# A post-norm decoder layer: the causal softmax weights as 32-bit integers, their low halves and the row maxima split by GpSimd

## The chip, the cores and the metric

The kernel runs on one core of one Trainium2 chip. The metric is device time in microseconds (us), the median of the runs shown. The engines are named as the profile names them: PE (TensorE) multiplies matrices, PEld is its weight load, DVE is VectorE, ACT is ScalarE, POOL is GpSimd, and SP (SyncE) issues nearly all DMAs. Each engine works through its own list in order and waits on semaphores.

## The reference

One decoder layer over x (4, 1024, 512): a causal attention with 16 heads of width 32, a masked attention against a context, a quantised gated feed-forward block, each followed by a sum with its input and a layer norm. The change lies in the first attention only:

```
scores = jnp.einsum('bhqd,bhkd->bhqk', q, k) * (1.0 / np.sqrt(hd)) + bias[None]
attn = jax.nn.softmax(scores, axis=-1)
out = jnp.einsum('bhqk,bhkd->bhqd', attn, v)
...
x = _layernorm(x + _L0_attn_ref(x, ...), axis=-1)
x = _layernorm(x + _L0_xattn_ref(x, ctx_1024, ctx_1024, mask), axis=-1)
x = _layernorm(x + _L0_ffn_ref(x, ...), axis=-1)
```

The bias is a slope per head times the distance, and half of a square is masked: even heads look back, odd heads look ahead.

## The kernel before

The phases run one after the other: preparation (weights and projections, all stored in two fp16 parts), the causal attention ("self"), its output projection, the cross attention, the feed-forward block. `attention_phase` is written once for both attentions, with `causal` choosing between them.

The self phase treats 4 x 16 = 64 heads in 16 batches of 4. A head has 8 units (UH) of 128 rows. Each head passes through two rounds of products:

1. Scores by query (`scores`, L1003): PE multiplies a block of 128 queries by its keys into one of two PSUM tiles `sc`; DVE (`maxima`, L1256) adds the bias strip of the head and takes the row maximum into `qmax`. The unit widths within a head are 1024, 128, 896, 256, 768, 384, 640, 512. PE may run two units ahead of DVE, because there are two tiles.
2. When a head's maxima are complete, PE turns them (`turn_max`, L1011), ACT scales them to an fp16 row `mrow` (`max_row`, L1150), and SP copies this row by DMA into one row of the head's query operand `qa` (`load_max`, L840).
3. Scores by key (`key_scores`, L1039 and L1042): PE multiplies 128 keys by the queries; the extra row of `qa` subtracts the maximum. ACT (`exps`, L1142) takes the exponential into `p32` as fp32. Four `p32` buffers hold a pair of units each, always 1152 columns.
4. POOL (`low`, L1368) subtracts from each pair its bf16 upper half and writes the rest as fp16 into `plo`. PE (`values`, L1068 and L1069) multiplies the upper halves and the rest by the values into the PSUM tiles `ob`.
5. At the end of a head ACT copies the first 33 columns of `ob` (`oraw`, L1197), DVE adds the other 32 columns out of PSUM (`gather`, L1279), takes the reciprocal of the row sum (L1285) and scales the result into `ost` (L1292).

The order is written out by hand as steps: at step t PE does the scores of unit t+19, the key scores of unit t+6 and the values of unit t. DVE runs `gather` at the first step of the next head and `scale` two steps later. POOL does `low` for unit t+5. ACT does the row of maxima ahead of the fifth unit of the head before.

SP's list has one burst in each head: it waits for `row_made`, loads the row of maxima of head n+2 (L840), then for head n+4 six query and key tiles (`load_head`, L830), the bias strip (`load_strip`, L851) and the position row (`load_place`, L846); the values (L836) follow. The strip of head n+4 is waited for by DVE at that head's first `maxima`, the queries and keys by PE at its first `scores`.

Of the kernel before, what the change touches and what calls it, by code (L numbers as in the profile page):

```python
# [43 lines left out]
MAGIC = 12582912.0  # L44
QMAX = 32767.0
EPS = 1e-5
RES = 6


# [558 lines left out]
def attention_phase(nc, c, name, causal, q_dram, k_dram, v_dram, out_dram, mb_dram=None, nm_dram=None, place_dram=None, kept=None, spare=None, following=None, x1_dram=None, moments=None):  # L608
# [13 lines left out]
    with ExitStack() as ctx:  # L622
# [7 lines left out]
        ka = [sb(f"ka{j}", [P, S], F16) for j in range(NQK)]  # L630
        kx = [sb(f"kx{j}", [2 * HD, GT], F16) for j in range(0 if causal else NQK)]
        vh = [sb(f"vh{j}", [P, ST, VW], F16) for j in range(NQK)]
        p32 = [sb(f"p32_{j}", [P, PW], F32) for j in range(NPP)]
        plo = [sb(f"plo{j}", [P, PW], F16) for j in range(NPP)]
        junk = [sb(f"junk{j}", [P, S], BF16) for j in range(2)]
        qmax = [sb(f"qmax{j}", [P, ST], F32) for j in range(2)]
        mrow = [sb(f"mrow{j}", [ST, P], F16) for j in range(NQK)]
        oraw = [sb(f"oraw{j}", [P, ST, HD + 1], F32) for j in range(2)]
        osum = [sb(f"osum{j}", [P, ST, HD], F32) for j in range(2)]
        rden = [sb(f"rden{j}", [P, ST], F32) for j in range(2)]  # L640
        ost = sb("ost", [P, ST, HB * HD], F32)
        sc = [kit.ps(f"{name}_sc{j}", [P, S]) for j in range(2)]
        stp = [kit.ps(f"{name}_st{j}", [P, GT]) for j in range(2)]
        ob = [kit.ps(f"{name}_o{j}", [P, ST // 2, VW]) for j in range(2)]

        qk_in = [sem(f"qk_in{j}") for j in range(NQK)]
        mrow_in = [sem(f"mrow_in{j}") for j in range(NQK)]
# [12 lines left out]

        stood = sem("stood")
        if causal:
            kc = sb("kc", [P, ST], F32)
# [61 lines left out]

        QKS = 96 if causal else 112
        CS = chunks_before(HB * UH) - 1
        KR = 3 * HD + (2 if causal else 1)

        def steps(eng, prologue, step, with_row=None):  # L730

# [54 lines left out]
        def high_of(u):  # L786

            j, b = spot(u)
            return p32[j][:, b:b + width(u)].bitcast(BF16).rearrange("p (q h) -> p q h", h=2)[:, :, 1]

        def lows_of(u):

# [26 lines left out]
        with nc.Block() as block:  # L819

            @block.sync
            def _(sp):
# [15 lines left out]
                def load_max(i, n):  # L838
                    sp.wait_ge(row_made, i * HB + n + 1)
                    sp.dma_start(qa[n % NQK][3 * HD:3 * HD + 1, :].rearrange("o (a c) -> o a c", a=ST),  # L840
                                 mrow[n % NQK][:]).then_inc(mrow_in[n % NQK], 16)

                def load_place(i, n):

# [142 lines left out]
            def _(pe):  # L987
# [33 lines left out]
                def key_scores(i, u):  # L1021
# [1 line left out]
                    n, at, kt = keys_of(u)  # L1023
                    j = n % NQK
                    if at == 0:
                        pe.wait_ge(mrow_in[j], (i + n // NQK + 1) * 16)
# [21 lines left out]
                def values(i, u):  # L1048

                    n, at, kt = keys_of(u)  # L1050
                    if at == 0:
                        pe.wait_ge(v_in[n % NQK], i * 16 + 16)
                        pe.wait_ge(o_read, (i * HB + n) * 2 + 2)
                    pe.wait_ge(expd, i * CS + chunks_by(u) + 2)
                    if on_vector(u):
                        pe.wait_ge(lo_v, i * LV + lows_by(u, True))
# [5 lines left out]
                    for qt in range(a // P, z // P):  # L1062
                        q = slice(qt * P - a, qt * P - a + P)
                        out = ob[qt // 4]
                        first = at == 0 and qt % 4 == 0
                        last_kt = at == max(keys_of(n * UH + k)[1] for k in range(UH)
                                            if query_range(n, keys_of(n * UH + k)[2])[0] <= qt * P < query_range(n, keys_of(n * UH + k)[2])[1])
                        nc.tensor.matmul(out[:, qt % 4, :], high[:, q], vh[n % NQK][:, kt, :], start=first, stop=False, skip_group_check=True)  # L1068
                        mm = nc.tensor.matmul(out[:, qt % 4, 0:HD + 1], rest[:, q], vh[n % NQK][:, kt, 0:HD + 1],  # L1069
                                              start=False, stop=last_kt, skip_group_check=True)  # L1070
                    mm.then_inc(pv_done, 1)
                    return mm
# [33 lines left out]
            def _(act):  # L1106
# [39 lines left out]
                def max_row(i, n, cc):  # L1146

                    act.wait_ge(chunked, i * CS + cc + 1)
                    act.wait_ge(mrow_in[n % NQK], (i + n // NQK) * 16)
                    nc.scalar.mul(mrow[n % NQK][:], stp[cc % 2][0:ST, 0:P], -1.0 / BIG).then_inc(expd, 1)  # L1150
                    act.wait_ge(expd, i * CS + cc + 3)
                    act.sem_inc(row_made, 1)
# [25 lines left out]
                def step(i, t, last):  # L1178
# [12 lines left out]
                    if t % UH == UH - 1:  # L1191
# [2 lines left out]
                        act.wait_ge(pv_done, i * (HB * UH) + t + 1 + PRIME)  # L1194
                        act.wait_ge(o_scaled, head)
                        for j in range(2):
                            nc.scalar.copy(oraw[n % 2][:, 4 * j:4 * j + 4, :], ob[j][:, :, 0:HD + 1]).then_inc(o_half, 1)  # L1197

                SCALED = {2: (0, 1), 3: (2, 3), 4: (4, 5), 5: (6, 7)}
                steps(act, prologue, step)  # L1200
# [6 lines left out]
            def _(dve):  # L1207
# [17 lines left out]
                def bias_columns():  # L1225
# [6 lines left out]
                    nc.vector.tensor_scalar(columns, columns, SM, None, ALU.mult).then_inc(columns_made, 1)  # L1232
# [39 lines left out]
                def gather(i, n):  # L1272

                    head = i * HB + n
                    dve.wait_ge(o_scaled, head)
                    for j in range(2):
                        qs = slice(4 * j, 4 * j + 4)
                        dve.wait_ge(o_half, head * 2 + j + 1)
# [3 lines left out]
                def scale(i, n):  # L1282

                    head, m = i * HB + n, n % HB
                    nc.vector.reciprocal(rden[n % 2][:], oraw[n % 2][:, :, HD]).then_inc(o_recip, 1)  # L1285
                    if not causal:
                        return
                    dve.wait_ge(o_recip, head + 1)
                    dve.wait_ge(o_read, head * 2 + 4)
                    if m == 0:  # L1290
                        dve.wait_ge(o_out, i * 16)
                    nc.vector.tensor_tensor(ost[:, :, m * HD:(m + 1) * HD], osum[n % 2][:],  # L1292
                                            rden[n % 2][:].unsqueeze(2).to_broadcast([P, ST, HD]), ALU.mult).then_inc(o_scaled, 1)

                def prologue():
# [42 lines left out]
            def _(pool):  # L1338
# [23 lines left out]
                def low(i, u):  # L1362
                    if lows_of(u) is None:
                        return
                    pool.wait_ge(expd, i * CS + chunks_by(u) + 2)
                    j, a, z = lows_of(u)
                    high = p32[j][:, a:z].bitcast(BF16).rearrange("p (q h) -> p q h", h=2)[:, :, 1]
                    nc.gpsimd.tensor_tensor(plo[j][:, a:z], p32[j][:, a:z], high, ALU.subtract).then_inc(lo_g, 1)  # L1368

                def prologue():  # L1370
                    if causal:
                        pool.wait_ge(slopes_made, H)
                        pool.wait_ge(ramp_made, 2)
                        for n in BY_POOL:
                            nc.gpsimd.tensor_scalar(strips[:, n, 0:S], ramp[n % 2][:], slopes[:, n:n + 1], 1.0, ALU.mult, ALU.mult).then_inc(strip_made, 1)
                    for u in range(ELEAD - 1):
                        low(0, u)

                def step(i, t, last):
                    if within(last, t + ELEAD - 1):  # L1380
                        low(i, t + ELEAD - 1)

                def add_row(i, t):

# [220 lines left out]
def low_half(t, dt):  # L1605

    return t.bitcast(dt).rearrange("p (n h) -> p n h", h=2)[:, :, 0]
# [812 lines left out]
```

## Time and profile before

| what | value |
|---|---|
| median of 3 runs | 3027.47 us (3025.81 to 3027.73) |
| the profiled execution | 3024.01 us, its span 3022.2 us |
| mean granted TensorE clock | 0.955 |
| busy share of the span | PE 87%, DVE 77%, ACT 62%, POOL 59% |
| first and last row of maxima of the self phase | 384.0 and 959.4 us |

The self phase runs from about 380 to 970 us. Its 64 heads are alike, so that one head read closely tells what the phase does; the heads that the section on rows shows lie between 700 and 711 us. The granted clock is 1.00 throughout from 450 to 900 us.

### The profile page before, as it was taken

To read this page: it belongs to the slowest core of one execution; us is meant where nothing else is said; L and a number is where in the kernel's file an instruction comes from. 1 tells how busy PE (TensorE), PEld (TensorE's weight loads), DVE (VectorE), ACT (ScalarE), POOL (GpSimd) and SP (SyncE) were. 2 spreads that over 40 slices of the span, in tenths; PEclk is the share of its full clock that TensorE was granted. 3 is DMA by queue.
4 is the path that set the end of the run, shared out by engine and by line. 5 is a ranking of instruction groups with operands and counts; after the bars stand their busy time and mean duration, and the time that the engine had idled before them with its cause. 6 is when DMAs were issued, how large, how long until landed. Compare 5 with 4: busy or idle time off the path is not lost. (4 is left out here: it accounts for less than half of the span.)

```text
span 3022.2 us, 76934 instructions
## 1 busy us (share of the span) xinstructions
PE 2632.2 (87%) x24211; PEld 1416.0 (47%) x24211; DVE 2322.1 (77%) x4433; ACT 1871.0 (62%) x3765; POOL 1784.6 (59%) x950
## 2 busy tenths in 40 slices
PE   7999788888887969999999999993999999704999
PEld 4555345555554534555555555551444444301444
DVE  8888778888886777888888888875434467798776
ACT  3444377777776536777777777774333577696333
POOL 3444489999997318999999999995000244300000
PEclk9999899999999989999999999996999999856999
DMA  8999734444444761223233233225544688897432
GB/s 304 334 327 328 242 96 136 128 136 128 131 136 129 258 225 45 52 84 89 79 111 96 79 111 96 79 62 170 186 152 167 213 268 291 282 408 280 135 109 83
DMA packets 327408, 511.12 MB, mean 169 GB/s; under 512 B 40108, under 2 KB 160940, under 8 KB 327288
## 3 DMA queue, kind: packets, MB, share of 16 engines
q1 hardware_dynamic: 323816, 502.94, 50.3%
q0 software_dynamic: 1952, 6.29, 0.6%
q8 instruction: 58, 0.95, 0.1%
q10 hardware_dynamic: 1520, 0.43, 0.1%
q14 instruction: 62, 0.51, 0.0%
HBM read 262.27 MB, written 194.28 MB: 151 GB/s over the span
## 5 line engine op out<-in xcount | busy, mean ns | idle before, releaser
L1368 POOL TENSOR_TENSOR cross_plo<-cross_p 128x2048 f16<-128x2048 f32 (+1 forms) x256 | 859.7, 3389 | 45.7 <-ACT cross_p L1142 45.7
L1256 DVE CUSTOM_DVE_ANT_0 cross_junk<-cross_sc,rows 128x1024 bf16<-128x1024 f32 x512 | 617.7, 1221 | 108.8 <-PE cross_sc L997 99.4
L1142 ACT ACTIVATE cross_p<-cross_st 128x512 f32<-128x512 f32 x1024 | 556.1, 595 | 208.6 <-PE cross_st L1044 208.5
L1368 POOL TENSOR_TENSOR self_plo<-self_p 128x1152 f16<-128x1152 f32 x256 | 547.7, 2156 | 40.0 <-ACT self_p L1142 38.7
L1142 ACT ACTIVATE self_p<-self_st,self_strip 128x512 f32<-128x512 f32 (+3 forms) x768 | 412.7, 583 | 136.1 <-PE self_st L1042 111.9
L1256 DVE CUSTOM_DVE_ANT_0 self_junk<-self_sc,self_strip 128x1024 bf16<-128x1024 f32 (+7 forms) x512 | 375.0, 753 | 76.7 <-PE self_sc L1003 70.9
L1039 PE MATMUL cross_st<-cross_qa,cross_ka 97*128 97x512 f16 x1024 | 395.2, 386 | 3.5 <-DMA cross_qa<-cross_mrow 2.0
L1044 PE MATMUL cross_st<-rows,idbig 128*128 128x512 f16 x1024 | 390.6, 381 | 0.0
L1068 PEld LDWEIGHTS cross_o<-cross_vh,cross_p 128*128 128x128 bf16 x4096 | 270.1, 97 | 77.2 <-issue 22.3
L1068 PE MATMUL cross_o<-cross_vh,cross_p 128*128 128x65 f16 x4096 | 297.5, 191 | 6.0 <-POOL cross_plo L1368 5.6
L1990 POOL TENSOR_SCALAR v_w<-v_w 128x512 f32<-128x512 f32 x96 | 60.1, 626 | 395.0 <-ACT v_w L1967 394.9
L1069 PE MATMUL cross_o<-cross_vh,cross_plo 128*128 128x33 f16 x4096 | 291.0, 179 | 0.0
L1069 PEld LDWEIGHTS cross_o<-cross_vh,cross_plo 128*128 128x128 f16 x4096 | 249.2, 96 | 53.4
L1003 PE MATMUL self_sc<-self_ka,self_qa 96*128 96x512 f16 (+3 forms) x768 | 211.4, 330 | 60.3 <-DVE self_qmax L1256 53.9
L1039 PE MATMUL self_st<-self_qa,self_ka 98*128 98x512 f16 (+3 forms) x768 | 234.1, 333 | 32.3 <-ACT self_p L1142 27.5
L137 PE MATMUL gt_acc<-rows,wg_hi 128*128 128x512 f16 x768 | 228.4, 379 | 0.7 <-DVE rows L124 0.7
L996 PE MATMUL cross_sc<-cross_ka,cross_qa 32*128 32x512 f16 x512 | 200.2, 391 | 21.4 <-DMA cross_kx<-scr_k_hi 12.4
L997 PE MATMUL cross_sc<-cross_kx,cross_qa 32*128 32x512 f16 x512 | 200.2, 391 | 0.0
L1068 PE MATMUL self_o<-self_vh,self_p 128*128 128x65 f16 x2304 | 190.2, 192 | 2.4 <-POOL self_plo L1368 2.4
L1853 DVE TENSOR_REDUCE gt_tmax<-gt_y 128x512 f32 x96 | 65.8, 685 | 160.4 <-ACT gt_y L1818 160.4
L1039 PEld LDWEIGHTS cross_st<-cross_qa,cross_ka 97*128 97x128 f16 x1024 | 99.7, 97 | 189.0 <-ACT cross_p L1142 94.8
L1069 PE MATMUL self_o<-self_vh,self_plo 128*128 128x33 f16 x2304 | 184.0, 179 | 0.0
(277 smaller groups left out, 6021.2 us busy)
## 6 DMA issues: line engine op xcount, KB each, us to landing
self_strip<-self_strips SPq DMA_DIRECT2D x60, 516.0 KB, 3.1
scr_gate<-gt_y SPq DMA_DIRECT2D x96, 256.0 KB, 2.1
v_w<-scr_gate SPq DMA_DIRECT2D x96, 256.0 KB, 4.2
scr_h<-v_w SPq DMA_DIRECT2D x96, 256.0 KB, 4.1
scr_up<-v_y SPq DMA_DIRECT2D x48, 256.0 KB, 4.4
wu_hi<-scr_h SPq DMA_DIRECT2D x24, 512.0 KB, 9.6
wu_lo<-scr_h SPq DMA_DIRECT2D x24, 512.0 KB, 10.3
j_u<-scr_up SPq DMA_DIRECT2D x24, 512.0 KB
```

Of the source, the lines that this page charges most:

```text
L137: mm = nc.tensor.matmul(out, a, b, start=(n == 0), stop=(n == len(terms) - 1))
L996: nc.tensor.matmul(sc[slot % 2][:, 0:GT], qa[j][0:HD, qt * P:(qt + 1) * P], ka[j][0:HD, 0:GT], start=True, stop=True)
L997: nc.tensor.matmul(sc[slot % 2][:, GT:S], qa[j][HD:2 * HD, qt * P:(qt + 1) * P], kx[j][HD:2 * HD, :], start=True, stop=True).then_inc(scor ...
L1003: mm = nc.tensor.matmul(sc[slot % 2][:, k - k0:k - k0 + w], qa[j][0:3 * HD, qt * P:(qt + 1) * P], ka[j][0:3 * HD, k:k + w], start=True, st ...
L1039: mm = nc.tensor.matmul(out[:, 0:w], lhs, qa[j][0:KR, q0:q1], start=True, stop=causal)
L1044: mm = nc.tensor.matmul(out[:, 0:w], c["idbig"][:], nm[kt][:, q0:q1], start=False, stop=True)
L1068: nc.tensor.matmul(out[:, qt % 4, :], high[:, q], vh[n % NQK][:, kt, :], start=first, stop=False, skip_group_check=True)
L1069: mm = nc.tensor.matmul(out[:, qt % 4, 0:HD + 1], rest[:, q], vh[n % NQK][:, kt, 0:HD + 1], start=False, stop=last_kt, skip_group_check=True)
L1142: nc.scalar.activation(p32[j][:, b + q0 - a:b + q1 - a], stp[cc % 2][:, 0:q1 - q0], ACT.Exp, bias=bias, scale=SM).then_inc(expd, 1)
L1256: nc.vector.tensor_tensor_reduce(junk[slot % 2][:, 0:w], sc[slot % 2][:, 0:w], bias, 1.0, -3e38, ALU.add, ALU.max, qmax[n % 2][:, qt:qt + ...
L1368: nc.gpsimd.tensor_tensor(plo[j][:, a:z], p32[j][:, a:z], high, ALU.subtract).then_inc(lo_g, 1)
L1853: nc.vector.tensor_reduce(tmax[:, ds(g * FT + o, 1)], y[o % NY][:], AX.X, ALU.max, apply_absolute_value=True).then_inc(maxed, 1)
```

## The change

Only the causal phase is changed. ACT writes the exponential times 2^26 as a 32-bit integer (the factor is added to the bias columns). The upper 16 bits of such a number are read as fp16 by PE; the lower 16 bits are read by POOL as unsigned 16-bit integers, multiplied by 2^-16 and written as fp16, in one instruction with one input (L1397 after). The two sums are kept apart: `ob` becomes 98 columns wide for a block, ACT copies all 98, and DVE adds them with one TENSOR_TENSOR and one SCALAR_TENSOR_TENSOR out of `oraw`. PE waits for ACT's copies and no longer for DVE's `gather`. The row of maxima is scaled by ACT to fp32 (`mfull`); POOL casts it to fp16 and takes the rest (`split_max`), and two DMAs bring the two rows into `qa`. `begun` is a semaphore that nobody waits for.

```diff
+UNIT = 26
...
+        OW = VW + HD + 1 if causal else VW
+        RW = OW if causal else HD + 1
+        LOW = VW if causal else 0
...
-        KR = 3 * HD + (2 if causal else 1)
+        KR = 3 * HD + (3 if causal else 1)
+        MAX_IN = 32 if causal else 16
...
                     sp.wait_ge(row_made, i * HB + n + 1)
                     sp.dma_start(qa[n % NQK][3 * HD:3 * HD + 1, :].rearrange("o (a c) -> o a c", a=ST),
                                  mrow[n % NQK][:]).then_inc(mrow_in[n % NQK], 16)
+                    if causal:
+                        sp.dma_start(qa[n % NQK][3 * HD + 2:3 * HD + 3, :].rearrange("o (a c) -> o a c", a=ST),
+                                     mlow[n % NQK][:]).then_inc(mrow_in[n % NQK], 16)
...
-                        pe.wait_ge(o_read, (i * HB + n) * 2 + 2)
+                        if causal:
+                            pe.wait_ge(o_half, (i * HB + n) * 2)
+                        else:
+                            pe.wait_ge(o_read, (i * HB + n) * 2 + 2)
...
                     act.wait_ge(chunked, i * CS + cc + 1)
+                    if causal:
+                        act.wait_ge(row_made, i * HB + n - 1 if n > 1 or not isinstance(i, int) or i > 0 else 0)
+                        nc.scalar.mul(mfull[n % 2][:], stp[cc % 2][0:ST, 0:P], -1.0 / BIG).then_inc(expd, 1)
+                        return
...
-                            nc.scalar.copy(oraw[n % 2][:, 4 * j:4 * j + 4, :], ob[j][:, :, 0:HD + 1]).then_inc(o_half, 1)
+                            nc.scalar.copy(oraw[n % 2][:, 4 * j:4 * j + 4, :], ob[j][:, :, 0:RW]).then_inc(o_half, 1)
...
+                    if causal:
+                        raw = oraw[n % 2]
+                        dve.wait_ge(o_half, head * 2 + 2)
+                        nc.vector.tensor_tensor(raw[:, :, 0:HD], raw[:, :, 0:HD], raw[:, :, HD + 1:VW], ALU.add).then_inc(o_read, 1)
+                        dve.wait_ge(o_read, head * 2 + 3)
+                        nc.vector.scalar_tensor_tensor(out=osum[n % 2][:], in0=raw[:, :, 0:HD + 1], scalar=2.0 ** 24, in1=raw[:, :, VW:OW],
+                                                       op0=ALU.mult, op1=ALU.add).then_inc(o_read, 1)
+                        return
...
+                    if causal:
+                        pool.sem_inc(begun, 1)
+                        nc.gpsimd.tensor_scalar(plo[j][:, a:z], low_half(p32[j][:, a:z], U16), 2.0 ** -16, None, ALU.mult).then_inc(lo_g, 1)
+                        return
...
+                def split_max(i, n, cc):
+
+                    pool.wait_ge(expd, i * CS + cc + 3)
+                    pool.wait_ge(mrow_in[n % NQK], (i + n // NQK) * MAX_IN)
+                    pool.sem_inc(begun, 1)
+                    nc.gpsimd.tensor_copy(mrow[n % NQK][:], mfull[n % 2][:]).then_inc(row_high, 1)
+                    pool.wait_ge(row_high, i * HB + n + 1)
+                    nc.gpsimd.tensor_tensor(mlow[n % NQK][:], mfull[n % 2][:], mrow[n % NQK][:], ALU.subtract).then_inc(row_made, 1)
+
+                def late_max(i, u, last):
+                    if causal and u % UH == TURN and within(last, u):
+                        split_max(i, u // UH + 1, turn_before(u))
...
                 def step(i, t, last):
                     if within(last, t + ELEAD - 1):
                         low(i, t + ELEAD - 1)
+                    late_max(i, t + ELEAD, last)
```

POOL at the start of the self phase, before: a strip of bias (`strips`), then one `low` for each pair of units (`plo` from `p32`).

```order
L1375 TENSOR_SCALAR self_strips<-self_ramp0,self_slopes 128x1024
L1368 TENSOR_TENSOR self_plo0<-self_p32_0 128x1152
L1368 TENSOR_TENSOR self_plo1<-self_p32_1 128x1152
L1368 TENSOR_TENSOR self_plo2<-self_p32_2 128x1152
L1368 TENSOR_TENSOR self_plo3<-self_p32_3 128x1152
```

POOL at the same place, after (four pairs make one head).

```order
L1407 TENSOR_SCALAR self_strips<-self_ramp0,self_slopes 128x1024
L1418 CAST self_mrow0<-self_mfull0 8x128
L1420 TENSOR_TENSOR self_mlow0<-self_mfull0,self_mrow0 8x128
L1397 TENSOR_SCALAR self_plo0<-self_p32_0 128x1152
L1397 TENSOR_SCALAR self_plo1<-self_p32_1 128x1152
L1418 CAST self_mrow1<-self_mfull1 8x128
L1420 TENSOR_TENSOR self_mlow1<-self_mfull1,self_mrow1 8x128
L1397 TENSOR_SCALAR self_plo2<-self_p32_2 128x1152
L1397 TENSOR_SCALAR self_plo3<-self_p32_3 128x1152
```

The two parts of the next head's row of maxima now stand in POOL's list behind the second `low` of a head.

SP's burst of one head in the steady part, before.

```order
L830 DMA self_qa<-scr_q_hi 32x1024 x2
L830 DMA self_qa<-scr_q_lo 32x1024
L830 DMA self_ka<-scr_k_hi 32x1024
L830 DMA self_ka<-scr_k_lo 32x1024
L851 DMA self_strip<-self_strips 128x1032
```

Ahead of these five rows stands one DMA (L840) before. After, two stand there:

```order
L848 DMA self_qa<-self_mrow 1x8x128
L851 DMA self_qa<-self_mlow 1x8x128
L838 DMA self_qa<-scr_q_hi 32x1024 x2
L838 DMA self_qa<-scr_q_lo 32x1024
L838 DMA self_ka<-scr_k_hi 32x1024
L862 DMA self_strip<-self_strips 128x1032
```

The burst has one DMA more, between the wait for the row of maxima and the loads of the head four further on.

## Rows read from the trace of the kernel before

**Rows 1.** Stretch, us, PE, PEld, DVE, ACT, POOL busy, clock, DMA, GB/s; line 1150.

```profile
500.00:900.00 400.00, 339.96 (x4666) 209.46 (x4663) 343.62 (x890) 302.89 (x667) 379.97 (x178) 1.00 0.42 131
L1150 ACT ACTIVATE self_mrow<-self_st x65: 250/250/268, 384.0 to 959.4; 8x128 f16<-8x128 f32 x65
```

**Rows 2.** Line 1368, durations min/median/max, and who waited for it.

```profile
L1368 POOL TENSOR_TENSOR self_plo<-self_p x256: 2102/2108/3083, 389.2 to 965.0; 128x1152 f16<-128x1152 f32 x128
...
  PE self_o L1068: 2.4, 2
```

**Rows 3.** Waits from 500 to 900 us: us in total, times, longest; SP's own last.

```profile
PEld self_sc L1003 <- DVE self_qmax L1256: 58.4, 111, 0.9
PE self_sc L1003 <- DVE self_qmax L1256: 36.9, 67, 0.8
SPq L840 <- ACTq L1152: 135.2, 45, 4.0
```

**Rows 4.** DVE in one head: start us, us, engine, line, operation, [idle before].

```profile
701.92 1.09 DVE L1256 CUSTOM_DVE_ANT_0 self_junk<-self_sc,self_strip 128x896 bf16<-128x896 f32 x1 [0.62 <-PE self_sc L1003]
...
702.93 0.48 DVE L1279 TENSOR_TENSOR self_osum<-self_o,self_oraw 128x128 f32<-128x128 f32 x2
703.33 0.41 DVE L1256 CUSTOM_DVE_ANT_0 self_junk<-self_sc,self_strip 128x256 bf16<-128x256 f32 x1
...
705.53 1.54 DVE L1292 TENSOR_TENSOR self_ost<-self_osum,self_rden 128x256 f32<-128x256 f32 x1
...
708.78 1.22 DVE L1256 CUSTOM_DVE_ANT_0 self_junk<-self_sc,self_strip 128x1024 bf16<-128x1024 f32 x1 [0.36 <-PE self_sc L1003]
```

**Rows 5.** Line 1292 over all 64 heads, durations min/median/max in ns.

```profile
L1292 DVE TENSOR_TENSOR self_ost<-self_osum,self_rden x64: 424/1536/1822, 405.6 to 970.0; 128x256 f32<-128x256 f32 x64
```

**Rows 6.** DVE at the start of the phase, while POOL scales the strips: four copies.

```profile
378.38 2.10 DVE L1235 COPY self_strip<-self_strips 128x8 f32<-128x8 f32 x4
```

**Rows 7.** The same head on POOL, ACT, PE and SP.

```profile
700.06 0.25 ACT L1150 ACTIVATE self_mrow<-self_st 8x128 f16<-8x128 f32 x1
700.24 2.11 POOL L1368 TENSOR_TENSOR self_plo<-self_p 128x1152 f16<-128x1152 f32 x1 [0.20 <-ACT self_p L1142]
700.38 0.68 SPq L840 DMA_DIRECT2D self_qa<-self_mrow  x1
701.15 0.55 PE L1003 MATMUL self_sc<-self_ka,self_qa 96*128 96x512 f16 x2
702.23 0.37 SPq L830 DMA_DIRECT2D self_qa<-scr_q_lo  x1
702.44 0.43 ACT L1197 COPY self_oraw<-self_o 128x132 f32<-128x132 f32 x2
702.62 6.42 POOL L1368 TENSOR_TENSOR self_plo<-self_p 128x1152 f16<-128x1152 f32 x3 [0.27 <-ACT self_p L1142]
704.25 0.56 SPq L851 DMA_DIRECT2D self_strip<-self_strips  x1
709.05 0.25 ACT L1150 ACTIVATE self_mrow<-self_st 8x128 f16<-8x128 f32 x1
```

**Rows 8.** DMA issues: times, KB each, median us to landing.

```profile
self_strip<-self_strips SPq DMA_DIRECT2D x60, 516.0 KB, 3.1
```

**Rows 9.** POOL's groups by form: busy us, mean ns of one, idle before.

```profile
L550 POOL TENSOR_TENSOR qk_out<-y,qk_out 128x512 f16<-128x512 f32 x64 | 74.1, 1158 | 146.7 <-DVE qk_out L510 146.7
L1994 POOL TENSOR_SCALAR v_w<-v_w 128x512 f32<-128x512 f32 x96 | 59.0, 615 | 0.0
L1375 POOL TENSOR_SCALAR self_strips<-self_ramp,self_slopes 128x1024 f32<-128x1024 f32 x5 | 5.5, 1127 | 0.1
L1355 POOL TENSOR_SCALAR_AFFINE_SELECT self_tri<-self_tri 128x128 f16<-128x128 f16 x2 | 0.6, 294 | 0.3
```

**Rows 10.** ACT's groups by form, from 500 to 900 us.

```profile
L1142 ACT ACTIVATE self_p<-self_st,self_strip 128x384 f32<-128x384 f32 x90 | 52.1, 579 | 16.4 <-PE self_st L1042 16.4
L1142 ACT ACTIVATE self_p<-self_st,self_strip 128x128 f32<-128x128 f32 x88 | 33.3, 379 | 0.0
```

More of the change, by code:

```diff
@@ L632, in attention_phase @@
         vh = [sb(f"vh{j}", [P, ST, VW], F16) for j in range(NQK)]
-        p32 = [sb(f"p32_{j}", [P, PW], F32) for j in range(NPP)]
+        p32 = [sb(f"p32_{j}", [P, PW], I32 if causal else F32) for j in range(NPP)]
         plo = [sb(f"plo{j}", [P, PW], F16) for j in range(NPP)]
@@ L637, in attention_phase @@
         mrow = [sb(f"mrow{j}", [ST, P], F16) for j in range(NQK)]
-        oraw = [sb(f"oraw{j}", [P, ST, HD + 1], F32) for j in range(2)]
-        osum = [sb(f"osum{j}", [P, ST, HD], F32) for j in range(2)]
+        OW = VW + HD + 1 if causal else VW
+        RW = OW if causal else HD + 1
+        LOW = VW if causal else 0
+        oraw = [sb(f"oraw{j}", [P, ST, RW], F32) for j in range(2)]
+        osum = [sb(f"osum{j}", [P, ST, HD + 1 if causal else HD], F32) for j in range(2)]
         rden = [sb(f"rden{j}", [P, ST], F32) for j in range(2)]
@@ L643, in attention_phase @@
         stp = [kit.ps(f"{name}_st{j}", [P, GT]) for j in range(2)]
-        ob = [kit.ps(f"{name}_o{j}", [P, ST // 2, VW]) for j in range(2)]
+        ob = [kit.ps(f"{name}_o{j}", [P, ST // 2, OW]) for j in range(2)]
         qk_in = [sem(f"qk_in{j}") for j in range(NQK)]
@@ L662, in attention_phase @@
         if causal:
+            mfull = [sb(f"mfull{j}", [ST, P], F32) for j in range(2)]
+            mlow = [sb(f"mlow{j}", [ST, P], F16) for j in range(NQK)]
+            row_high, begun = sem("row_high"), sem("begun")
             kc = sb("kc", [P, ST], F32)
@@ L788, in high_of @@
             j, b = spot(u)
-            return p32[j][:, b:b + width(u)].bitcast(BF16).rearrange("p (q h) -> p q h", h=2)[:, :, 1]
+            return p32[j][:, b:b + width(u)].bitcast(F16 if causal else BF16).rearrange("p (q h) -> p q h", h=2)[:, :, 1]
         def lows_of(u):
@@ L1025, in key_scores @@
                     if at == 0:
-                        pe.wait_ge(mrow_in[j], (i + n // NQK + 1) * 16)
+                        pe.wait_ge(mrow_in[j], (i + n // NQK + 1) * MAX_IN)
                         if causal:
@@ L1067, in values @@
                                             if query_range(n, keys_of(n * UH + k)[2])[0] <= qt * P < query_range(n, keys_of(n * UH + k)[2])[1])
-                        nc.tensor.matmul(out[:, qt % 4, :], high[:, q], vh[n % NQK][:, kt, :], start=first, stop=False, skip_group_check=True)
-                        mm = nc.tensor.matmul(out[:, qt % 4, 0:HD + 1], rest[:, q], vh[n % NQK][:, kt, 0:HD + 1],
+                        nc.tensor.matmul(out[:, qt % 4, 0:VW], high[:, q], vh[n % NQK][:, kt, :], start=first, stop=causal and last_kt,
+                                         skip_group_check=True)
+                        mm = nc.tensor.matmul(out[:, qt % 4, LOW:LOW + HD + 1], rest[:, q], vh[n % NQK][:, kt, 0:HD + 1],
                                               start=False, stop=last_kt, skip_group_check=True)
@@ L1231, in bias_columns @@
                     dve.wait_ge(columns_made, 1)
-                    nc.vector.tensor_scalar(columns, columns, SM, None, ALU.mult).then_inc(columns_made, 1)
+                    nc.vector.tensor_scalar(columns, columns, SM, UNIT * float(np.log(2.0)), ALU.mult, ALU.add).then_inc(columns_made, 1)
                     dve.wait_ge(columns_made, 2)
@@ L1284, in scale @@
                     head, m = i * HB + n, n % HB
-                    nc.vector.reciprocal(rden[n % 2][:], oraw[n % 2][:, :, HD]).then_inc(o_recip, 1)
                     if not causal:
+                        nc.vector.reciprocal(rden[n % 2][:], oraw[n % 2][:, :, HD]).then_inc(o_recip, 1)
                         return
+                    dve.wait_ge(o_read, head * 2 + 4)
+                    nc.vector.reciprocal(rden[n % 2][:], osum[n % 2][:, :, HD]).then_inc(o_recip, 1)
                     dve.wait_ge(o_recip, head + 1)
-                    dve.wait_ge(o_read, head * 2 + 4)
                     if m == 0:
                         dve.wait_ge(o_out, i * 16)
-                    nc.vector.tensor_tensor(ost[:, :, m * HD:(m + 1) * HD], osum[n % 2][:],
+                    nc.vector.tensor_tensor(ost[:, :, m * HD:(m + 1) * HD], osum[n % 2][:, :, 0:HD],
                                             rden[n % 2][:].unsqueeze(2).to_broadcast([P, ST, HD]), ALU.mult).then_inc(o_scaled, 1)
@@ L1375, in prologue @@
                             nc.gpsimd.tensor_scalar(strips[:, n, 0:S], ramp[n % 2][:], slopes[:, n:n + 1], 1.0, ALU.mult, ALU.mult).then_inc(strip_made, 1)
+                        split_max(0, 0, 0)
                     for u in range(ELEAD - 1):
                         low(0, u)
+                        late_max(0, u + 1, False)
+                def split_max(i, n, cc):
[8 more added lines that the diff above has]
+                        split_max(i, u // UH + 1, turn_before(u))
                 def step(i, t, last):
```

## The prediction

> **What bounds the kernel now.** I read the busy times by stretch first. From 500 to 900 us POOL is busy 95%, DVE 86%, PE 85%, ACT 76%, at a granted clock of 1.0 [rows 1]. POOL looks like the bound. The list of waits says otherwise: nobody waits for POOL's `low` (PE twice in the whole phase, 2.4 us [rows 2]), while PE waits for DVE's maxima, 58.4 us in this stretch at the weight load alone [rows 3]. POOL keeps pace; DVE bounds. POOL's part in it shows in one place: `ost` takes 1.54 us in the head shown, 424 ns at best over the phase [rows 4, 5]. Its two inputs lie in SBUF and so do those of POOL's `low`, which fills the time. At the very start of the phase four DVE copies of 8 columns take 2.10 us beside POOL's strips [rows 6], so a one-input POOL instruction delays DVE too.
>
> The Trainium skill says this as a rule ("SBUF — State Buffer", Who interferes with whom): a VectorE instruction with two SBUF inputs contends with a GpSimd instruction that reads SBUF, and the later one waits for the whole of the other. The 0.42 and 1.54 us agree. By it the new gather, which reads both inputs from SBUF, falls under the wait that the old one, with one input in PSUM, escaped; without it the sum below would be 0.3 us a head lower, 3051 us.
>
> One head takes (959.4 - 384.0) / 64 = 8.99 us [rows 1]. In the head shown DVE goes without a pause from 701.92 to about 708.4: the pass over 896 columns, gather 0.48, further passes, `ost` 1.54, two passes; then it waits 0.36 and 0.62 us for PE's scores, which need the tile that DVE has just freed [rows 4].
>
> SP has a chain of its own. It waits for the row of maxima in each head (135.2 us in 45 waits, 3.0 each [rows 3]) and then issues its burst. In the head shown the row ends at 700.31, its DMA is issued at 700.38, the strip of the head four further on at 704.25 [rows 7], landing 3.1 us later [rows 8], at 707.35. DVE starts that head's first pass, 1024 columns, at 708.78 [rows 4]: a spare of 1.43 us. That spare is what I watch.
>
> **The change part by part.** All durations are from the profiled execution (3024.0 us; span 3022.2), 3.5 us below the median of the runs shown.
>
> POOL's `low`: 256 times 2.108 us go [rows 2]. In their place a TENSOR_SCALAR of 1152 columns: 615 ns at 512 columns and 1127 at 1024 [rows 9] give 1.0 ns a column and 0.1 fixed, so 1.25 us. No row has a 16-bit input with a step of two: at least 1.13 (1024 columns), at most the 2.11 of today. I take 1.25, the same kind of instruction.
>
> The Trainium skill has a dearer price for such a loop: 1.8 cycles an element as the best case of a GpSimd kernel ("GPSIMD Engine Reference", Elementwise — side-by-side cycle accounting), an estimate of 1.73 us here. Its own example of 512 elements is 769 ns where rows 9 have 615. By its figure the total would be 3097 us.
>
> `split_max`, 64 times: a cast and a subtraction over 8x128, with a wait for the first between them. Nearest rows: 294 ns for 128x128 with 0.15 us idle before it, 1158 / 4 = 290 for a quarter of a TENSOR_TENSOR [rows 9]. I take 0.25 + 0.15 + 0.4 = 0.8 us; between 0.5 and 1.1. It stands behind a `low`, so `row_made` comes that much later. Now POOL's `low` begins at 700.24 [rows 7]; I put it at 700.30 for the extra semaphore instruction. It ends at 701.55, the rest at 702.42, SP wakes at 702.49 instead of 700.38: 2.11 late. The second DMA adds an issue: 0.37 to 0.68 us [rows 7]; I take 0.54 with its gap. Behind them in SP's list are six loads and the strip, all 2.65 us late. The strip lands at 710.00, DVE's pass over 1024 starts at 710.05 instead of 708.78. The six query and key tiles are 2.65 late too, but issued ahead of the strip and an eighth of its size each; I give them no term of their own.
>
> ACT's copies: 98 columns a block instead of 33, 392 instead of 132. ACT's slope is (579 - 379) / 256 = 0.78 ns a column [rows 10], so 0.2 us each. The pair that ends at 702.87 [rows 7] ends at 703.28. ACT has a quarter of its time free; the copies matter because DVE's gather waits for both.
>
> DVE's gather: now 702.93 to 703.41 [rows 4]. After: ready at 703.35, but POOL's next `low`, now at 702.62, begins at 702.68 and runs to 703.93 [rows 7]. Then 0.42 (the free `ost` [rows 5], same size), 0.12 for the wait between the two, 0.42: to 704.89, 1.48 later. `ost` then finds POOL idle between pairs and takes 0.42, not 1.54: 1.12 back. With the small overlaps of instructions I take a net 0.3 us a head lost, from -0.3 (gather never held up) to 1.2 (`ost` held up as now).
>
> PE's wait moves from DVE's gather to ACT's copies, which end before it: nothing. 98 or 99 rows, fp16 or bf16 weights, the split sums: same instructions, same columns; I cost them at nothing. ACT's integer output I cost at nothing too; no row has one, and behind the 24% that ACT is idle 2.2 us a head could hide.
>
> **The sum.** The late strip costs in a loop of two heads. From the row of maxima (700.06) to DVE's pass: 9.99 us. The pass and the way to PE: 1.22 + 0.07; PE's scores of 896 columns come at 711.34, 11.28 after the row. From these scores to the next row but one: now 709.05 - 701.15 = 7.90 [rows 7], after 8.2 with the gather. Two heads take 19.48, one 9.74, 0.75 more than 8.99. Of 60 strips [rows 8] I count 58, the others falling into start and end: 43 us. Once, the first row of maxima is 1.3 us later with nothing beside it. 3024.0 + 44 = 3068 us; against the median it would be 3072, and I stay with 3068. With 1.13, 0.5 and 0.32 for POOL and the DMA a head takes 9.36: 3046. With 2.11, 1.1 and 0.72 it takes 10.84: 3133.
>
> **The rivals.**
> Only DVE's path counts, because the strip lands sooner than I put it or the row is not held behind `low`: 0.3 us by 62 heads, 3043 us. For it: the spare of 1.43 us; against it: SP's list is in order and 3.0 us of it are a wait for this row.
>
> POOL is quick enough, and the kernel is faster. If `low` and `split_max` together take under 0.83 us, SP's burst keeps inside its spare and POOL is done before the gather asks: it then costs 0.42 + 0.12 + 0.42 from 703.35, 0.83 later than now after overlaps, and `ost` gives 1.12 back: -0.29 by 62 heads, 3006 us. For it: the port wait at `ost` is the largest single loss in DVE's head. Against it: 1.13 us for 1024 columns is above the point already.
>
> The 16-bit input with a step is no cheaper than now: 3133 us. For it: no row shows such an input; against it: the four-byte step is the fp32 one's.
>
> Nothing measurable: `low` near 0.9 us, gain and loss cancel, 3024 us.
>
> **How the numbers follow.** The forecast 0.56, DVE's path alone 0.15, the quick POOL 0.13, the dear input 0.10, nothing 0.06. 0.2% is 6 us, about what a measurement here can tell from no change. Slower: 0.56 + 0.15 + 0.10, less a little of the second: 0.80; faster 0.13; same 0.07. The forecast's own range is 3046 to 3095. The stated one reaches down to the edge of nothing, 3022, and up to 3105, leaving out the quick POOL and most of the dear input.
>
> **What would show it.** `low` near 1.25 us and POOL's share down to some 60%; SP's first DMA of a burst 2.1 us later after ACT's row; DVE's 1024 pass waiting for a DMA of `self_strip`; two SBUF additions near 0.4 us with the first lengthened by POOL; `ost` near 0.42; heads of 9.7 us. It is wrong if no DVE or PE wait names a DMA, if `ost` stays near 1.5, or if heads come under 8.99.

## The result, and the profile after

| | before | after |
|---|---|---|
| median | 3026.89 us | 3302.93 us (3296.78 to 3307.25, 4 runs) |
| profiled execution, span | 3024.01, 3022.2 us | 3296.78, 3295.0 us |
| mean granted TensorE clock | 0.955 | 0.901 |
| one head of the self phase | 8.99 us | 13.12 us |

The kernel became 9.1% slower (ratio 1.0911, interval 1.089 to 1.0931). The prediction, 3068 us with a range up to 3105, had the sign and missed the size: the loss is 276 us, not 44.

It lies in the self phase. A head takes (1223.3 - 383.6) / 64 = 13.12 us; 64 x (13.12 - 8.99) = 264 us of the 273 between the two spans. Read the busy times first, from 500 to 900 us (columns as in [rows 1]):

```profile
500.00:900.00 400.00, 297.03 (x3178) 171.22 (x3175) 265.70 (x609) 224.61 (x456) 397.34 (x184) 0.80 0.29 90
```

POOL is busy 397 of 400 us, every other engine less than before. The lines of the row of maxima and of `low`, what `low` waited for and who waited for it (answering [rows 1 and 2]):

```profile
L1166 ACT ACTIVATE self_mfull<-self_st x65: 249/266/268, 383.6 to 1223.3; 8x128 f32<-8x128 f32 x65
...
L1397 POOL TENSOR_SCALAR self_plo<-self_p x256: 3112/3113/3153, 389.8 to 1232.7; 128x1152 f16<-128x1152 uint16 x128
...
  ACT self_p L1157: 4.9, 1
...
  PEld self_o L1082: 8.4, 36
```

`low` takes 3.11 us, 2.70 ns a column, where the prediction took 1.25 and named the 2.11 of before as the upper bound. It waited for ACT once in 256 times, for 4.9 us: otherwise its input lay ready. POOL in one head after (it answers POOL in [rows 7]):

```profile
699.96 0.28 POOL L1418 CAST self_mrow<-self_mfull 8x128 f16<-8x128 f32 x1
700.32 0.49 POOL L1420 TENSOR_TENSOR self_mlow<-self_mfull,self_mrow 8x128 f16<-8x128 f32 x1
700.79 12.42 POOL L1397 TENSOR_SCALAR self_plo<-self_p 128x1152 f16<-128x1152 uint16 x4
713.18 0.28 POOL L1418 CAST self_mrow<-self_mfull 8x128 f16<-8x128 f32 x1
```

The next cast begins where the fourth `low` ends: 713.18 - 699.96 = 13.22 us, all POOL's own work. POOL bounds the phase. Yet hardly anybody waits for `low` by name (36 weight loads, 8.4 us). What the others wait for is a step further on, the rows of maxima that stand in POOL's list behind a `low`. The waits from 500 to 900 us, and SP's own (answering [rows 3]):

```profile
DVE self_junk L1275 <- PE self_sc L1014: 97.1, 76, 2.0
...
PE self_st L1050 <- DMA self_qa<-self_mlow: 63.8, 30, 2.2
...
DVE self_junk L1275 <- DMA self_strip<-self_strips: 25.4, 15, 2.5
...
SPq L848 <- POOL self_mlow L1420: 206.9, 31, 7.6
```

In this stretch of 30 heads PE waits for the DMA of the low row 30 times, DVE for the strip 15 times. Before, the list of waits has neither. DVE in one head, and its first pass of the next (answering [rows 4]):

```profile
699.37 0.66 DVE L1298 TENSOR_TENSOR self_oraw<-self_oraw 128x256 f32<-128x256 f32 x1 [0.32 <-ACT self_oraw L1216]
700.07 0.46 DVE L1300 SCALAR_TENSOR_TENSOR self_osum<-self_oraw 128x264 f32<-128x264 f32 x1
...
702.38 1.57 DVE L1320 TENSOR_TENSOR self_ost<-self_osum,self_rden 128x256 f32<-128x256 f32 x1
705.93 0.82 DVE L1275 CUSTOM_DVE_ANT_0 self_junk<-self_sc,self_strip 128x640 bf16<-128x640 f32 x1 [1.99 <-PE self_sc L1014]
...
721.80 1.23 DVE L1275 CUSTOM_DVE_ANT_0 self_junk<-self_sc,self_strip 128x1024 bf16<-128x1024 f32 x1 [1.16 <-DMA self_strip<-self_strips]
```

The line of `ost` over all heads (answering [rows 5]):

```profile
L1320 DVE TENSOR_TENSOR self_ost<-self_osum,self_rden x64: 425/1569/3144, 411.6 to 1239.1; 128x256 f32<-128x256 f32 x64
```

`ost` is long still: it asks at 702.38 and ends at 703.95, and POOL's first `low` of this head ends at 700.79 + 12.42 / 4 = 703.90. The Trainium skill's rule ("SBUF — State Buffer", Who interferes with whom) says this: the later of the two waits for the whole of the other. The trace agrees but for the end: a free `ost` takes 0.42 us [rows 5], and this one ends 0.05 us after the `low`, so it went on a little before the `low`'s recorded end.

ACT's groups from 500 to 900 us answer [rows 10]: the exponential to 32-bit integers takes what it took to fp32 (579 and 379 ns), the copies 0.22 us more than before (487 ns instead of 272).

```profile
L1157 ACT ACTIVATE self_p<-self_st,self_strip 128x384 int32<-128x384 f32 x61 | 35.3, 579 | 22.4 <-PE self_st L1053 22.4
...
L1216 ACT COPY self_oraw<-self_o 128x392 f32<-128x392 f32 x62 | 26.8, 487 | 0.0
L1157 ACT ACTIVATE self_p<-self_st,self_strip 128x128 int32<-128x128 f32 x61 | 23.1, 378 | 13.5 <-PE self_st L1053 13.3
```

### The profile page after: what moved, and what is told of

The parts are those of the page before. It is cut to its first block and busy times, and to the rows that moved or that the text cites. A ratio compares the mean times of both kernels' runs of the same rounds, so it can differ in the third digit from the quotient of the medians.

```text
span 3295.0 us, 77518 instructions
## 1 busy us (share of the span) xinstructions
PE 2774.0 (84%) x24211; PEld 1481.7 (45%) x24211; DVE 2392.6 (73%) x4433; ACT 1906.7 (58%) x3765; POOL 2078.3 (63%) x1080
## 5 line engine op out<-in xcount | busy, mean ns | idle before, releaser
L1397 POOL TENSOR_SCALAR self_plo<-self_p 128x1152 f16<-128x1152 uint16 x256 | 794.8, 3114 | 4.9 <-ACT self_p L1157 4.9
L1157 ACT ACTIVATE self_p<-self_st,self_strip 128x512 int32<-128x512 f32 (+3 forms) x768 | 417.8, 582 | 363.7 <-PE self_st L1053 226.6
L1050 PE MATMUL self_st<-self_qa,self_ka 99*128 99x512 f16 (+3 forms) x768 | 290.8, 411 | 176.9 <-DMA self_qa<-self_mlow 136.1
L1014 PE MATMUL self_sc<-self_ka,self_qa 96*128 96x512 f16 (+3 forms) x768 | 258.0, 396 | 46.1 <-DVE self_qmax L1275 41.6
L1050 PEld LDWEIGHTS self_st<-self_qa,self_ka 99*128 99x128 f16 x768 | 83.5, 109 | 329.0 <-issue 164.7
L1082 PE MATMUL self_o<-self_vh,self_p 128*128 128x65 f16 x2304 | 224.0, 206 | 5.2 <-POOL self_plo L1397 5.2
L1084 PE MATMUL self_o<-self_vh,self_plo 128*128 128x33 f16 x2304 | 211.8, 194 | 0.0
L1082 PEld LDWEIGHTS self_o<-self_vh,self_p 128*128 128x128 f16 x2304 | 194.2, 113 | 38.0 <-issue 21.1
## 6 DMA issues: line engine op xcount, KB each, us to landing
wu_lo<-scr_h SPq DMA_DIRECT2D x24, 512.0 KB, 10.5
```

The costliest lines, as they stand in the source:

```text
L1014: mm = nc.tensor.matmul(sc[slot % 2][:, k - k0:k - k0 + w], qa[j][0:3 * HD, qt * P:(qt + 1) * P], ka[j][0:3 * HD, k:k + w], start=True, st ...
L1050: mm = nc.tensor.matmul(out[:, 0:w], lhs, qa[j][0:KR, q0:q1], start=True, stop=causal)
L1082: nc.tensor.matmul(out[:, qt % 4, 0:VW], high[:, q], vh[n % NQK][:, kt, :], start=first, stop=causal and last_kt, skip_group_check=True)
L1084: mm = nc.tensor.matmul(out[:, qt % 4, LOW:LOW + HD + 1], rest[:, q], vh[n % NQK][:, kt, 0:HD + 1], start=False, stop=last_kt, skip_group_ ...
L1157: nc.scalar.activation(p32[j][:, b + q0 - a:b + q1 - a], stp[cc % 2][:, 0:q1 - q0], ACT.Exp, bias=bias, scale=SM).then_inc(expd, 1)
L1397: nc.gpsimd.tensor_scalar(plo[j][:, a:z], low_half(p32[j][:, a:z], U16), 2.0 ** -16, None, ALU.mult).then_inc(lo_g, 1)
```

## The experiments

### What makes `low` 3.11 us: its input?

One rival in the prediction was that the 16-bit input with a step is dear. Four kernels change only the input of the one instruction.

```diff
-tensor_scalar(plo[j][:, a:z], low_half(p32[j][:, a:z], U16), 2.0 ** -16, None, ALU.mult)
+tensor_scalar(plo[j][:, a:z], p32[j][:, a:z].bitcast(U16)[:, 0:z - a], 2.0 ** -16, None, ALU.mult)   # u16_packed
+tensor_scalar(plo[j][:, a:z], low_half(p32[j][:, a:z], I16), 2.0 ** -16, None, ALU.mult)              # i16_step
+tensor_scalar(plo[j][:, a:z], <upper halves as F16, step 2>, 2.0 ** -16, None, ALU.mult)              # f16_step
+tensor_scalar(plo[j][:, a:z], p32[j][:, a:z].bitcast(F32), 2.0 ** -16, None, ALU.mult)                # f32_in
```

> The changed kernel, but POOL reads the first 1152 16-bit integers of each pair next to each other instead of every second one; the low parts are therefore other numbers. If the conversion from an integer is what costs, the instruction stays at 3.1 us, a head at 13.2 and the time at 3300 us. If the step of two is what costs, the instruction falls to about 1.25 us (1.13 at 1024 columns of fp32) and the time to 3040 to 3100 us.

> The changed kernel, but POOL reads the low halves as signed 16-bit integers, still every second one; low parts over half a unit of the high part come out negative. If any integer input or any two-byte step costs, 3.1 us an instruction and 3300 us in all. If only the unsigned kind costs, about 1.25 us and 3040 to 3100 us.

> The changed kernel, but POOL reads the upper halves as fp16, every second one, where it should read the low halves as integers. If the integer costs, the instruction falls to about 1.25 us and the time to 3040 to 3100 us. If the two-byte step or the fp16 output costs, it stays at 3.1 us and 3300 us.

> The changed kernel, but POOL reads the four-byte numbers whole, as fp32; the low parts are then not those of the softmax weights. This is the form whose rows the prediction used, with an fp16 output. If the fp16 output costs, 3.1 us and 3300 us. Otherwise about 1.25 us an instruction, and the rest of the prediction is put to the test: 9.7 us a head and 3068 us if the burst of loads behind the late row of maxima decides, 9.3 us and 3043 us if only DVE's path counts, under 9.0 us and below 3024 us if POOL's shorter hold on the port is worth more than the added work.

Measured, with one run each (before: 3024.96 us): 3308.2, 3306.9, 3306.5 and 3292.5 us, and a median `low` of 3113, 3113, 3116 and 3116 ns. With plain fp32 as input the line reads

```profile
L1397 POOL TENSOR_SCALAR self_plo<-self_p x256: 3114/3116/3155, 389.0 to 1232.4; 128x1152 f16<-128x1152 f32 x128
```

So neither the type, nor the sign, nor the step of the input is the cause. The rival of the dear input, at 3133 us the nearest in size, gave the wrong reason.

### Its output, or the number of operations?

```diff
-tensor_scalar(plo[j][:, a:z], low_half(p32[j][:, a:z], U16), 2.0 ** -16, None, ALU.mult)
+tensor_scalar(plo[j][:, a:z], low_half(p32[j][:, a:z], U16), 2.0 ** -16, 1.0, ALU.mult, ALU.mult)     # two_op
+tensor_scalar(p32[j][:, a:z].bitcast(F32), p32[j][:, a:z].bitcast(F32), 1.0, None, ALU.mult)          # f32_out
```

`f32_out` writes fp32 in place, and `plo` is filled with zeros once; `two_op` adds a second multiplication, by 1.0, and is otherwise the changed kernel.

> The changed kernel, but POOL's instruction has one operation with fp32 in and fp32 out, over the pair itself, and the low parts are left zero. If the fp16 output is the slow part, about 1.25 us an instruction and under 3100 us in all. If the single operation is, 3.1 us and 3300 us.

> The changed kernel with a second operation given in POOL's instruction: times 2^-16, then times 1, instead of a single operation; 16-bit input with its step, fp16 output, and the result are as in the change. The rows of before that gave 1.13 us for 1024 columns all had two operations and an fp32 output. If the single operation is the slow form, the instruction falls to about 1.25 us; then the rest of the prediction is tested: 9.7 us a head and 3068 us if the late row of maxima and the loads behind it decide, 9.3 us and 3043 us if DVE's path alone does, under 9.0 us and under 3024 us if the shorter hold on the port is worth more. If the fp16 output is the slow part, 3.1 us and 3300 us as before.

One run each again. `f32_out`: 3313.1 us, `low` 3114 ns; the output is not it. `two_op`: 3088.65 us (before: 3029.08), and its `low` reads

```profile
L1397 POOL TENSOR_SCALAR self_plo<-self_p x256: 1150/1150/1827, 390.9 to 1026.1; 128x1152 f16<-128x1152 uint16 x128
```

Same input, same output, same columns, one more operation: 1.15 us instead of 3.11, and 214 us less for the kernel (3302.9 - 3088.65). What was priced wrong is the one-operation form of this instruction, 2.70 ns a column where the form with two takes 1.00. The single operation was a multiplication in every run; another one was not tried. Why the engine treats them so, no run here shows.

`two_op` is also the kernel that the prediction described. From 500 to 900 us POOL is busy 53%:

```profile
500.00:900.00 400.00, 332.46 (x4292) 199.39 (x4290) 303.61 (x816) 297.60 (x612) 213.54 (x244) 0.96 0.39 122
```

The wait that the prediction watched, DVE's for the strip, is in its list of waits, 31 times in 41 heads:

```profile
DVE self_junk L1275 <- DMA self_strip<-self_strips: 41.6, 31, 1.9
```

And ACT, POOL and SP in one head show how it comes about:

```profile
702.10 0.27 ACT L1166 ACTIVATE self_mfull<-self_st 8x128 f32<-8x128 f32 x1
...
703.44 0.28 POOL L1418 CAST self_mrow<-self_mfull 8x128 f16<-8x128 f32 x1
703.81 0.42 POOL L1420 TENSOR_TENSOR self_mlow<-self_mfull,self_mrow 8x128 f16<-8x128 f32 x1
...
704.25 0.67 SPq L848 DMA_DIRECT2D self_qa<-self_mrow  x1
704.97 0.63 SPq L851 DMA_DIRECT2D self_qa<-self_mlow  x1
709.15 0.57 SPq L862 DMA_DIRECT2D self_strip<-self_strips  x1
```

From ACT's row (ends 702.37) to SP's first DMA 1.88 us pass, before 0.07 [rows 7]: 1.81 later, predicted 2.1. From that row to the strip's issue 6.78 us, before 3.94: 2.84 later, predicted 2.65. The medians over the 40 heads from 500 to 900 us are 1.82 and 2.51 later: POOL's hold on the row is the 1.82, and nearly all of the rest is the second DMA, issued 0.72 us after the first in the head shown.

Of the 53 heads from the tenth to the 62nd, 45 take under 10.5 us and 9.56 in the mean (predicted 9.74), at a clock of 1.00. The other eight take 10.7 to 11.9, and these eight are the ones in which the granted clock falls, to a mean of 0.70 to 0.84. The head of 702.10 is one of them (columns as in [rows 1]):

```profile
705.10:711.80 6.70, 6.01 (x55) 3.60 (x55) 5.25 (x15) 4.16 (x9) 2.67 (x3) 0.59 0.43 139
```

A mean of 0.59 is mostly 1.2 GHz of the two levels 1.2 and 2.4. Ahead of it DVE has waited 1.31 us for a strip and PE 0.89 us for DVE, so that PE is busy 0.11 us of the one from 703 to 704. The 31 waits for a strip are of this size (1.34 us in the mean), and why the clock falls after some and not after others is not shown. Over the whole phase a head takes (1020.5 - 384.8) / 64 = 9.93 us.

### The two rows of maxima, alone and taken out

`before_two_rows` is the kernel before with `split_max`, the second DMA and the 99th row alone; its `low` is the old one of 2.11 us. `one_row` is `two_op` with one fp16 row written by ACT, as before.

```diff
 # before_two_rows, against the kernel before
+                    late_max(i, t + ELEAD, last)
...
 # one_row, against two_op
-        KR = 3 * HD + (3 if causal else 1)
-        MAX_IN = 32 if causal else 16
+        KR = 3 * HD + (2 if causal else 1)
+        MAX_IN = 16
...
-                        split_max(0, 0, 0)
...
-                        late_max(0, u + 1, False)
...
-                    late_max(i, t + ELEAD, last)
```

> The kernel before with one part of the change alone: the row of maxima in two rows, cast and split by POOL behind its low, with the second DMA. POOL's low stays the TENSOR_TENSOR of 2.11 us. By the prediction's loop (row 2.97 us later, burst 3.5 us later, strip at 710.9 instead of 707.35) a head takes 10.0 us and the whole 3090 us, with DVE's first pass of a head waiting for the strip. If SP's burst is hidden, POOL alone decides: four times 2.11 and 0.87 for the split, 9.35 us a head, 3047 us, and no wait of DVE names the strip.

> Two operations in POOL's instruction (1.15 us) and the row of maxima as in the kernel before, one fp16 row written by ACT, so that SP's burst is not late. Left of the change: integers, separate sums, longer copies, the new gather. If the late burst was the loss in the run with two operations (9.93 us a head), DVE's wait for the strip goes and DVE's path alone decides: the gather takes 1.6 us from the end of the 896 pass to the next pass instead of 0.4, and the final multiplication 0.43 instead of 1.5, so about 9.1 us a head and 3030 to 3040 us. If the time stays near 3089, the late burst was not the cause.

`before_two_rows`: 3113.75 us (one run; before: 3029.08), most heads 10.0 to 10.4 us, with the strip's wait in nearly every one (500 to 900 us):

```profile
DVE self_junk L1267 <- DMA self_strip<-self_strips: 58.6, 38, 2.1
```

`one_row`: 3026.06 us, ratio 1.000 (0.9991 to 1.001); the wait for the strip is gone from the trace and a head takes 9.01 us. So the two rows alone cost 85 us on top of before, and 63 us in `two_op`: they, and nothing else in the change, make SP's burst late. No run takes out POOL's hold or the second DMA by itself; the shares of the two are those read above from the rows of `two_op`.

`one_row` came in below what was expected of it, but not below before, although `ost` lies free in it. DVE's groups from 500 to 900 us (columns as in [rows 9]):

```profile
L1291 DVE TENSOR_TENSOR self_oraw<-self_oraw 128x256 f32<-128x256 f32 x44 | 36.9, 838 | 14.0 <-ACT self_oraw L1209 14.0
...
L1313 DVE TENSOR_TENSOR self_ost<-self_osum,self_rden 128x256 f32<-128x256 f32 x45 | 19.1, 425 | 2.6
L1293 DVE SCALAR_TENSOR_TENSOR self_osum<-self_oraw 128x264 f32<-128x264 f32 x44 | 19.1, 434 | 1.5
```

Per head before: gather 0.48 and `ost` 1.47 (1472 ns in this stretch) with 0.14 idle ahead of it, 2.10 us. In `one_row`: 0.32 waiting for ACT's copies, 0.84, 0.03, 0.43 for the second instruction, `ost` 0.43 with 0.06 ahead, 2.11 us. What DVE wins at `ost` it pays at the gather.

### The loads ahead of the row

```diff
 # loads_first, against two_op
-                    if k == UH - 1 and within(last, (n + 2) * UH):
-                        load_max(i, n + 2)
...
                             load_place(i, n + NQK)
+                    if k == UH - 1 and within(last, (n + 2) * UH):
+                        load_max(i, n + 2)
```

> Two operations in POOL's instruction and both rows of maxima, but SP issues the loads of the head four further on ahead of the wait for the rows. By the same theory the strip's lateness goes although the rows come as late as before: 9.1 us a head and 3030 to 3040 us, a little more if PE then waits for the second row. If PE's own wait for the rows is what costs, the time stays near 3089.

3052.95 us, ratio 1.0096 (1.0076 to 1.0115): 36 of the 63 us come back, less than expected. Three heads in four take 8.7 to 9.0 us, so the lateness of the loads was the cause there. Of the fourth heads most take 9.4 to 10.1 at a clock of 1.00, and five take 11.3 to 12.5 at a mean clock of 0.73 to 0.85. SP's waits from 500 to 900 us name what is late:

```profile
SPq L848 <- POOL self_mlow L1420: 88.2, 31, 4.5
SPq L872 <- DVE self_ost L1320: 23.8, 11, 2.7
```

At the end of each batch SP waits for `ost` at the store (11 times in 500 to 900 us), and now the next row of maxima stands behind that; PE waits for the DMA of the low row 11 times too (9.4 us).

### The gather later

In `one_row` POOL's `low` lies on the first addition (838 ns). Three kernels put `gather` later in DVE's list:

```diff
-                    n = to_finish(i, t, 0)
+                    n = to_finish(i, t, 2 if causal else 0)   # gather_late (from loads_first), one_row_late (from one_row)
+                    n = to_finish(i, t, 1 if causal else 0)   # one_row_k1 (from one_row)
```

> As the run with the loads first, and DVE's gather two units later, which the change makes possible because PE waits for ACT's copies only. DVE then neither waits for the copies (0.32 us a head) nor for POOL's hold on the port (0.4 us), so 0.7 us a head less than with the loads first: 8.4 to 8.6 us a head, 2985 to 3005 us, faster than the kernel before. If PE and ACT bound it at once, near 9.0 and 3024.

> One row of maxima written by ACT, two operations in POOL's instruction, DVE's gather two units later. The same as the run before without the work for the second row: equal to it if the rows no longer matter, some us faster if PE still waits for the second row there: 2980 to 3005 us.

> One row of maxima, the two-operation low, and VectorE's gather one unit later than in the one-row kernel (the gather two units later gave 3056.6 us, the one-row kernel 3026.1). In the one-row kernel the first addition of a gather takes 817 ns because POOL's low of 1.15 us lies on it, and the one at ost takes 425 ns because it lies free. Theory 1 (what a head costs is which of the two POOL's low lies on): one unit later the first addition falls into POOL's pause and takes 0.42 us, ost still lies free, and a head loses 0.4 us: 8.6 us a head, 64 heads, 26 us less, about 3000 us. Theory 2 (whatever VectorE saves, POOL's next low lands on the next two-input instruction, as in the kernel with the gather two units later): the second instruction of the gather or ost takes 0.8 to 1.3 us instead, 9.0 to 9.5 us a head, 3026 to 3056 us.

The first two missed: 3086.97 us, ratio 1.0209 (1.0192 to 1.0226), and 3056.57 us, 1.0104 (1.0087 to 1.0121). The first addition did come free (421 and 422 ns median), but in `one_row_late` heads of 8.7 us alternate with heads of 10.1, and in `gather_late` they run from 8.7 to 11.6. One of the long ones in `one_row_late`, and POOL beside it:

```profile
700.10 0.42 DVE L1291 TENSOR_TENSOR self_oraw<-self_oraw 128x256 f32<-128x256 f32 x1
700.56 1.29 DVE L1293 SCALAR_TENSOR_TENSOR self_osum<-self_oraw 128x264 f32<-128x264 f32 x1
702.47 1.24 DVE L1313 TENSOR_TENSOR self_ost<-self_osum,self_rden 128x256 f32<-128x256 f32 x1
...
700.41 1.15 POOL L1390 TENSOR_SCALAR self_plo<-self_p 128x1152 f16<-128x1152 uint16 x1 [1.02 <-ACT self_p L1154]
702.29 1.15 POOL L1390 TENSOR_SCALAR self_plo<-self_p 128x1152 f16<-128x1152 uint16 x1 [0.73 <-ACT self_p L1154]
```

The `low` at 700.41 ends at 701.56, and the addition that began at 700.56 ends at 701.85; the one at 702.29 ends at 703.44, `ost` at 703.71. One held-up instruction became two in such a head. That is not the whole loss. DVE's pass of 768 columns, ahead of which the gather stands in `one_row`, now waits for PE's scores in `one_row_late` (500 to 900 us):

```profile
L1268 DVE CUSTOM_DVE_ANT_0 self_junk<-self_sc,self_strip 128x768 bf16<-128x768 f32 x42 | 40.2, 958 | 18.4 <-PE self_sc L1011 18.4
```

That is 0.44 us a head, where in `one_row` this pass waits 0.0; in `gather_late` it waits 17.2 us in 40 heads. The place that the gather left is spent waiting. The instructions of gather and `ost`, with the idle time ahead of them, come to 2.27 us a head in the mean, against 2.11 in `one_row`.

`one_row_k1` is faster than both: 3005.45 us (before: 3027.95), ratio 0.9929 (0.9913 to 0.9946). The time is near Theory 1's, but its reason is not what happened. DVE's groups from 500 to 900 us:

```profile
L1291 DVE TENSOR_TENSOR self_oraw<-self_oraw 128x256 f32<-128x256 f32 x47 | 39.4, 838 | 0.0
...
L1313 DVE TENSOR_TENSOR self_ost<-self_osum,self_rden 128x256 f32<-128x256 f32 x47 | 23.1, 492 | 2.7
```

The first addition is as long as in `one_row`; its wait for ACT's copies, 14.0 us there (0.32 a head), is 0.0. Over the whole phase a head takes 8.65 us, 0.36 less than in `one_row`; no run takes that wait out by itself.

## Why the prediction was wrong

- **The step that failed: "I take 1.25, the same kind of instruction", bounded by "at most the 2.11 of today".** `low` took 3.11 us. The two TENSOR_SCALAR rows that gave 1.0 ns a column [rows 9] belong to lines that do two operations (`ALU.mult, ALU.mult` at L1375; `ALU.min, ALU.max` at L1994). The change's instruction does one. I matched name, engine and shape, and did not read the operations in the code. I also had no reason for the upper bound: a new form may cost more than the one it replaces.
- **"POOL keeps pace; DVE bounds"**: POOL kept pace before and in `two_op`, where it is busy 53%. At 3.11 us it could not: 4 x 3.11 + 0.28 + 0.09 + 0.49 = 13.3 us a head. The prediction had no case in which POOL is the bound; its dearest, 3133, still let DVE's path set the head.
- **The rival "no cheaper than now"** had the direction of the miss and the wrong cause: input type and step changed nothing in four kernels.
- **`split_max`, 0.8 us**: measured 0.28 + 0.09 + 0.42 = 0.79 in `two_op`; the sum was right.
- **The late burst and the spare of 1.43 us**: shown, by the wait that appears in `two_op` and `before_two_rows` and goes in `one_row`. The sum for it, 3068, met 3089, and that it came so near is in part luck. In `two_op` the 53 heads lose 30 us at 9.56 each, 0.57 a head where the prediction took 0.75; the eight with a fallen clock lose 14 more, the first nine heads 12 and the last two 4, and for these the prediction had next to no term (1.3 us, once).
- **The gather, "a net 0.3 us a head lost"**: `one_row` loses 0.02. The gather's first addition is held up and `ost` lies free, as predicted; three sizes were too dear. The addition ends 0.27 us after `low`, not 0.42; 0.03 us lie between the two additions, not 0.12; `low` takes 1.15, not 1.25.
- **Copies 0.2 us longer, integer output at nothing**: 0.22 and nothing, as the rows of ACT show.
- **The Trainium skill's dearer price** ("GPSIMD Engine Reference", Elementwise — side-by-side cycle accounting; 1.73 us as an estimate): the trace agrees with it for neither form, as 1.15 us lies below this best case and 3.11 far above. It spoke against a cheap `low`, and I set it aside with a row of another form; but its total of 3097 missed as well.

What stays open: the clock's dips. In the changed kernel the mean from 500 to 900 us is 0.80. PE works longer for the same products then; since POOL is busy 99% there, this cannot be what sets the head. In `two_op` the long heads and the dips go together without exception from the tenth to the 62nd head; whether the dip makes the head long, or one long wait makes both, was not tried.

## What to carry to other kernels

A row prices a new instruction only if its operations agree too, besides engine, name, shape and type: read the code of the line that gave the row, and where a form has no row, leave the upper bound open and ask at what price the engine's own work fills the head (here (8.99 - 0.86) / 4 = 2.03 us, with 0.86 for `split_max` after). Work on a row that a DMA queue waits for delays everything behind that wait in the queue, and the loss shows as a wait for a DMA of something else. When one held-up instruction is moved away from another engine's accesses, look what moves into its place.

## What the runs showed of the hardware that I had not expected

- GpSimd's TENSOR_SCALAR over 1152 columns: 3.11 us with one operation, a multiplication, in six kernels (inputs uint16 packed and with a step, int16, fp16, fp32; outputs fp16 and fp32), 1.15 us with two.
- VectorE's SCALAR_TENSOR_TENSOR and TENSOR_TENSOR out of SBUF were held up, in the head shown, where GpSimd's one-input `low` was running already when they began: 1.29 instead of 0.43 us, 1.24 instead of 0.42. Where DVE's instruction began first, it was not held up (0.42 us at 700.10, the `low` beginning at 700.41). From 500 to 900 us every held-up one (over 0.55 us) of `two_op`, `one_row` and `one_row_late` ends 0.27 to 0.28 us after the `low` that it met, and of the changed kernel, whose `low` has one operation, 0.05 us after. Its maxima, with one input in PSUM, kept their time beside POOL (1224 ns for 1024 columns before and in `one_row_k1`).
